# The order of TensorE's work at the end of a chunk: the last value tile between the second and third transposes

### What is the reference?

```python
def ffn(x, W_r, W_k, W_v, mu_r, mu_k):
    x_prev = shift_by_one_token(x)
    xr = mu_r * x + (1 - mu_r) * x_prev
    xk = mu_k * x + (1 - mu_k) * x_prev
    return sigmoid(xr @ W_r.T) * (square(relu(xk @ W_k.T)) @ W_v.T)

x = x + 0.5 * ffn(layernorm(x))
x = x + scan(layernorm(x))      # 16 states: h = exp(dt*A)*h + dt*x*B, sum over states of h*C
x = x + 0.5 * ffn(layernorm(x))
```

### What was edited?

The second feed-forward's value tile 3 is moved ahead of tile 2, and stands now between the second and the third tile of T1; tile 2 is the last piece ahead of the next chunk's first key product. Before, both stood behind the fourth tile of T1. No other line is changed; the phases in which the other engines read the moved pieces follow from the list.

```diff
          + some("R2", 2, 3)
          + some("T1", -1, 0)
          + some("V2", 2, 1)
-         + some("T1", -1, 1, 2, 3)
-         + some("V2", 2, 2, 3))
+         + some("T1", -1, 1)
+         + some("V2", 2, 3)
+         + some("T1", -1, 2, 3)
+         + some("V2", 2, 2))
```

### What did one profiled run look like?

How to read it: one execution, slowest core, us unless ns; L and a number is a source line. 1 busy time by engine, 2 the same in 40 slices (tenths; PEclk the granted TensorE clock), 3 DMA queues, 4 the chain that set the end, 5 groups by cost and what they waited for, 6 DMA issues and landing times. The chain is left out here.

```text
span 4165.4 us, 52881 instructions
## 1 busy us (share of the span) xinstructions
PE 4027.0 (97%) x16512; PEld 2268.5 (54%) x16512; DVE 3688.1 (89%) x4449; ACT 3448.3 (83%) x6082; POOL 3573.8 (86%) x1932
## 2 busy tenths in 40 slices
PE   6899999999999999999999999999999999999977
PEld 2555555555555555555555555555555555555543
DVE  1889999999999999899998999899999999899993
ACT  4788888888888888888888888888888888888873
POOL 2888988898988898898898889898989898889883
PEclk9899999999999999999999999999999999999988
DMA  2556655666665666565666665666565666555652
GB/s 70 119 124 138 138 128 126 142 139 139 137 130 125 143 140 138 135 134 124 143 140 137 136 137 118 143 140 138 137 134 124 140 140 140 130 128 127 135 127 48
DMA packets 218137, 542.86 MB, mean 130 GB/s; under 512 B 20545, under 2 KB 20801, under 8 KB 217474
## 3 DMA queue, kind: packets, MB, share of 16 engines
q0 software_dynamic: 107968, 333.49, 42.9%
q1 hardware_dynamic: 109890, 205.99, 15.8%
HBM read 171.35 MB, written 34.60 MB: 49 GB/s over the span
## 5 line engine op out<-in xcount | busy, mean ns | idle before, releaser
L486 POOL TENSOR_TENSOR dbx<-u,b_all 128x2048 f32<-128x2048 f32 x512 | 2548.9, 4981 | 50.4 <-DVE h L691 44.7
L691 DVE TENSOR_TENSOR_SCAN h<-dec,state,dbx 128x512 f32<-128x512 f32 x1536 | 1909.5, 1268 | 86.0 <-ACT dec L542 72.4
L542 ACT ACTIVATE dec<-dt,neg_a 128x512 f32<-128x512 f32 x2048 | 1413.8, 699 | 396.0 <-DVE h L691 385.0
L795 PEld LDWEIGHTS h_tok<-eye,h 128*128 128x128 f32 x8192 | 1025.3, 143 | 1064.1 <-issue 890.7
L795 PE MATMUL h_tok<-eye,h 128*128 128x128 f32 x8192 | 1251.7, 277 | 64.0 <-DVE xs L708 43.2
L854 PE MATMUL ring<-mixed,w_k 128*128 128x512 f32 x2048 | 998.3, 599 | 22.5 <-DVE mixed L745 22.5
L854 PE MATMUL ring<-w_r,mixed 128*128 128x512 f32 x2048 | 996.0, 595 | 0.0
L854 PE MATMUL ring<-w_v,key 128*128 128x512 f32 x2048 | 977.8, 593 | 0.0
L629 ACT ACTIVATE weighed<-h_tok,c_tok 128x512 f32<-128x512 f32 x1024 | 707.5, 691 | 195.0 <-PE h_tok L795 171.7
L708 DVE SCALAR_TENSOR_TENSOR xs<-h_tok,c_tok,xs 128x512 f32<-128x512 f32 x1024 | 747.9, 730 | 101.5 <-PE h_tok L795 99.3
L498 POOL DMA_DIRECT2D xs<-weighed x508 | 558.3, 1099 | 230.2 <-DMA xs<-weighed 127.5
(11 more groups left out here) (48 smaller groups left out, 2461.1 us busy)
## 6 DMA issues: line engine op xcount, KB each, us to landing
xs<-weighed POOLq DMA_DIRECT2D x508, 512.0 KB, 5.8
b_all<-scratch_b SPq DMA_DIRECT2D x512, 256.0 KB, 3.3
mixed<-current POOLq DMA_DIRECT2D x128, 512.0 KB, 6.8
xs<-in_x SPq DMA_DIRECT2D x32, 1024.0 KB, 7.5
out_y<-xs SPq DMA_DIRECT2D x32, 1024.0 KB, 8.3
w_k<-in_wk_t SPq DMA_DIRECT2D x1, 1024.0 KB, 7.4
w_r<-in_wr_t SPq DMA_DIRECT2D x1, 1024.0 KB, 9.4
w_v<-in_wv_t SPq DMA_DIRECT2D x1, 1024.0 KB
```

The costliest lines, as they stand in the source:

```text
L486: pool.tensor_tensor(dbx[:, (N * j + n) % DBX_DEEP], u[:], b_n, ALU.mult).then_inc(dbx_ready, 1)
L542: act.activation(dec[:, unit % 2], dt[:, j % 2, g], ACT.Exp, scale=neg_a[:, g, n:n + 1]).then_inc(dec_ready, 1)
L691: dve.tensor_tensor_scan(h[:, (N * j + n) % H_DEEP, g], dec[:, unit % 2], dbx[:, (N * j + n) % DBX_DEEP, g], 0.0 if j % PER_BATCH == 0 els ...
L795: ins = pe.transpose(h_tok[:, unit % 2, g * P:(g + 1) * P], h[:, (N * j + m) % H_DEEP, g, t * P:(t + 1) * P], eye[:])
```

### How long did it take before?

| | before |
|---|---|
| time, median of three runs | 4160.03 us |
| the profiled execution: its time, its span | 4167.18 us, 4165.4 us |
| TensorE matmuls busy | 4027.0 us, 97% |
| VectorE busy | 3688.1 us, 89% |
| GpSimd busy | 3573.8 us, 86% |
| ScalarE busy | 3448.3 us, 83% |
| mean granted TensorE clock | 0.982 |

### What did the forecast say?

The prediction took TensorE to bound the kernel, busy 496.34 of 500 us. A key product 0.9 us late at 29 boundaries adds 26 us, all landing in the time: forecast 4186 us, range 4160 to 4214.

### What happened to the run time?

The kernel now needs 0.75% more time.

| | before | after |
|---|---|---|
| time, median | 4158.38 us | 4193.17 us |
| spread, runs | 4156.49 to 4164.08, 4 | 4190.05 to 4194.43, 4 |
| the profiled execution: its time, its span | 4167.18 us, 4165.4 us | 4191.94 us, 4190.1 us |
| mean granted TensorE clock | 0.982 | 0.981 |

The ratio is 1.0075, with a 95% interval of 1.0063 to 1.0087: the change makes the kernel 0.75% slower, 34.8 us between the medians (0.84%; the ratio is not formed from the two medians). The two profiled executions differ by 24.7 us only, since the profiled one of before, at 4167.18 us, is longer than all four of its runs.

A forecast was written before the change was run, and what follows sets the result against it.

The forecast's parts named there:

- the waits that it puts before TensorE: Whole kernel: no work is added or removed, so every wait put before TensorE, busy 496.34 of 500 us, hurts.
- the key product would start late: Chunk boundaries: the first key product waits for the fourth T1 tile's mix, 0.9 us late at 29 boundaries, 26 us.
- ScalarE's eight operations: Before the key product: a weighing, three reads, a decay, three reads, begun at about 2096.4, end near 2101.2.
- VectorE would take the mix right behind ScalarE's last read: Before the key product: the 0.74 us mix follows reads ending near 2101.2 and ends near 2102.1.
- all of the wait lands in the time: Whole kernel: TensorE has no slack to make up the 26 us, so all of it lands in the time.
- the sum, 4186 us: Whole kernel: forecast time with the key product's 26 us wait counted in full; range 4160 to 4214 us.
- The way to the other side: Chunk boundaries: spread ScalarE reads save about 0.3 us of TensorE waits each, giving 4151 us; faster by over 0.2%: 0.09.

The follow-up runs named there:

- three kernels without it: The kernel before; the same with value tiles 2 and 3 exchanged, 4171.47 us; the changed kernel with mix earlier, read cut and DMA first, 4177.14 us.
- the sets: Follow-up runs came in two sets, each with its own run of the kernel before: 4172.89 us in the first, 4174.95 us in the second.

### Why was the prediction right in its direction and only half right in its cause?

The main cause of the loss is a pair of delays that the new order makes, one on GpSimd and one before TensorE's key product. First, the gated add of the moved value tile goes ahead of the DMA that adds the receptance's second half, so that DMA starts 1.2 us later; the chain of accumulating DMAs behind it runs late, and VectorE's statistics and TensorE wait for it. With that DMA alone put ahead of the add, the changed kernel fell from 4194.60 to 4182.94 us; with that DMA alone put later, the kernel before rose from 4174.95 to 4186.92 us (ratio 1.0031, 1.0018 to 1.0044). Second, the first key product of each chunk waits for the mix of the fourth T1 tile. With the DMA early, this wait alone left the kernel 8.0 us above the kernel before (ratio 1.0027, 1.0016 to 1.0039); with the wait taken away as well, by VectorE's mix put ahead of a scan and one ScalarE read cut to 1 of 512 columns (which leaves out a part of the result), it took 4177.14 us (ratio 1.0002, 0.9986 to 1.0018; the two intervals just overlap). By the medians the GpSimd delay is the larger, 12 us to 8, but their intervals do not tell them apart.

- That TensorE bounds the kernel and the change hurts by the waits that it puts before TensorE: right. TensorE was busy 496.34 of 500 us before and 493.80 after, at a granted clock of 1.00 both times.
- That the key product would start late, by 0.9 us at each of 29 boundaries: right in place and number of boundaries. The start is 0.72 us later at 22 of them and about 0.35 us at seven; with 0.08 us lost in the product itself the sum is 20.6 us, where 26 were forecast. That it came so near is partly luck: ScalarE began its operations at 2108.11, 5.4 us ahead of the earliest start that TensorE's own work allowed (the last turn starts at 2113.09 and takes 0.44 us), where the prediction had 4.9 us. VectorE's mix began 0.5 us later than assumed, and the two errors cancel.
- That ScalarE's eight operations would take 4.8 us from the tile's turn: right. They ran from 2108.11 to 2112.88.
- That VectorE would take the mix right behind ScalarE's last read: wrong. The timetable puts the mix one phase later, and in VectorE's program a scan of 1.27 us stands ahead of it; the mix started 0.50 us behind the read's end. A shorter ScalarE read changed nothing, the mix ahead of the scan cut the wait by 0.41 us. With the mix put ahead of the scan, VectorE stood idle for 0.64 us until the mix could begin, and the scan, which in the changed kernel began 4.28 us behind the start of the last two T1 transposes, began 5.67 us behind it. The Trainium skill's page "PSUM — Partial Sum Buffer", section "Engine vs sequencer instructions", states of ScalarE, VectorE and GpSimd that their queues are strict FIFO. The trace agrees, with this scan on VectorE.
- That all of the wait lands in the time, since TensorE has no slack: this is the step that failed. Of the 20.6 us the wait alone cost 8.0 us, with the receptance's DMA early. With that DMA late, the kernel took 4186.92 us in the old order of TensorE's work, without the wait, and 4194.60 us in the new order, with it: 7.7 us more (the intervals of the ratios overlap). The traces show where the rest can go: with the DMA early, TensorE's turns wait 6.6 us for VectorE's sums where the wait is and 11.4 to 18.2 us in three kernels without it; with the DMA late, 11.7 us where the wait is and 28.1 us in the old order without it. A TensorE that is held up before the key product waits less for VectorE later in the chunk; this reading rests on one trace of each kernel.
- The order of GpSimd's work was not looked at. That the sum, 4186 us, came near the measured 4193.17 us is luck: one of the two causes was missing from it, and the wait that it counted in full is partly hidden.
- The way to the other side, that spread reads keep ScalarE on time and take away TensorE's small waits of 0.29 us behind ScalarE's weighing: it did not come. From 350 to 3850 us they are 27 waits and 7.8 us after, 28 and 8.1 us before.

What stays open: why the accumulating DMA that starts at the same place lands later when the receptance's DMA starts 1.2 us nearer to it. The Trainium skill's page "DMA: Bandwidth & Descriptors", section "Issuing engines are not separate DMA queues", says that DMAs started by the scalar, sync or GpSimd engine run on the same 16 DMA engines and interleave; that the two overlap would fit this, but no run took their transfers apart. Open is how much the edits that took the wait away cost by themselves: with them and the DMA late the changed kernel took 4193.03 us (ratio 1.0047, 1.0032 to 1.0062), no less than without them, and its turns waited 35.8 us, where the kernel before with only the DMA later had 28.1. Open too is why the kernel before gained 14 to 17 us between the sets while the changed kernel hardly moved; with a first comparison of 34.8 us and a later one of 19.7 us, the shares of the two causes are shown for the later sets only.

### What carries over to other kernels?

Where one list orders one engine and a program derives the other engines' orders from it, read what the move does to each of them: here about half of the loss was an add that slipped ahead of a DMA on an engine the change does not name. A wait on the busiest engine need not be worth its length where other waits follow it (here 8.0 of 20.6 us), so take a suspected wait away and look where the next one ends, before its length is counted as gain. In a chain of transfers that each wait for the last landing, a start that is 1 us later can still be felt more than 20 us on.

### What did the runs show of the hardware that was not expected?

One 512 KB accumulating DMA started 1.2 us later changed the distance between the next two accumulating DMAs from 6.61 to 7.31 us, although the first of them started at the same place (18.51 and 18.50 us after the first T1 tile, averages of 29). The delay grew along the chain: 0.69, 0.96 and 1.84 us at the next three.
